# Attention and mixture-of-experts layer: two key operations on VectorE placed apart at the hand-over between batches

## What was changed

The function `key` is cut in two. Its first operation (keys plus bias, times the cosine) is issued in the step of pair 6 behind the fourth block's maxima and ahead of the third block's turn, instead of behind that turn. Its second operation (adding the rotated partner) becomes `key_added` and is issued in the step of pair 7, behind the second block's maxima and ahead of the first block's turn. The first batch, which is made ahead of the loop, keeps both in a row. The other engines' programs are unchanged.

```diff
--- before.py
+++ after.py
@@ -1033,6 +1033,8 @@
                 dve.wait_ge(proj[1], L.b1)
                 dve.scalar_tensor_tensor(out=k_rope[:], in0=src[:], scalar=b_a[:, 1:2], in1=rope[:, 0],
                                          op0=ALU.add, op1=ALU.mult).then_inc(k_read, 1)
+
+            def key_added(L):
                 dve.wait_ge(k_read, dve.snap(2 * L.b + 2))
                 dve.tensor_tensor(k_rope[0:ROPE], k_rope[0:ROPE], lat[0:ROPE], ALU.add).then_inc(k_full, 1)
 
@@ -1126,6 +1128,10 @@
                         if M is not None and M.pair == PAIRS - 1:
                             shifts(M)
                     else:
+                        if k == 3 and latents is not None:
+                            key(latents, q_bank)
+                        if k == 1 and values is not None:
+                            key_added(values)
                         turn_block(S, k - 1, O is None and S.pair < 2)
                     if k == 1 and O is not None and O.pair == PAIRS - 1:
                         residual(O)
@@ -1145,12 +1151,11 @@
                             dve.tensor_tensor(b_o[:], u_bank[:, 0:DIM], b_o[:], ALU.add).then_inc(attn_w_set, 1)
                         if O is not None and O.pair == PAIRS - 1:
                             some_stats(O, 0)
-                        if latents is not None:
-                            key(latents, q_bank)
 
             first = Item(dve, 0, 0)
             key_turned(first)
             key(first, bank[3])
+            key_added(first)
             query_turned(first)
             key_low(first)
             dve.wait_ge(m_made, 2)
```

## The program it belongs to

```python
ckv = x @ wkv_a_w + wkv_a_b
compressed_kv, k_pe = (ckv[..., :KV_LORA], ckv[..., KV_LORA:])
k_pe = k_pe.reshape(bs, seq_len, 1, ROPE)
...
k_pe = _apply_rope(k_pe, cos, sin)        # out_r = xr*c - xi*s, out_i = xr*s + xi*c
k_pe = jnp.broadcast_to(k_pe, (bs, seq_len, N_HEADS, ROPE))
...
scores = jnp.einsum('bqhd,bkhd->bhqk', qf, kf) / math.sqrt(V_HD)
probs = jax.nn.softmax(scores.astype(jnp.float32), axis=-1).astype(qf.dtype)
out = jnp.einsum('bhqk,bkhd->bqhd', probs, v)
```

## Baseline

| | |
|---|---|
| time, median of 3 | 1234.32 us (1233.88 to 1235.03) |
| the profiled execution: own time / span | 1232.11 us / 1230.2 us |
| mean granted TensorE clock of the profiled execution | 0.988 |
| PE busy | 1155.5 us (94%) |
| DVE (VectorE) busy | 969.2 us (79%) |
| ACT (ScalarE) busy | 743.6 us (60%) |
| POOL (GpSimd) busy | 753.4 us (61%) |
| maxima, L1114, DVE | x256, mean 1203 ns |
| turns, L1061, DVE | x256, mean 1234 ns |
| exponentials, L862, ACT | x512, mean 684 ns, and 198 ns to read each sum |

### Its profile

The page is one execution under the profiler, slowest core; times in us unless marked ns, Lnnn a source line. Parts: engine busy times, 40 slices in busy tenths (PEclk is TensorE's granted clock), DMA queues, the critical chain, the costliest instruction groups (busy, mean ns, idle before and its releaser), DMA issues.

```text
span 1230.2 us, 18996 instructions
## 1 busy us (share of the span) xinstructions
PE 1155.5 (94%) x5680; PEld 786.8 (64%) x5680; DVE 969.2 (79%) x1304; ACT 743.6 (60%) x1671; POOL 753.4 (61%) x568
## 2 busy tenths in 40 slices
PE   6899999999999999999999999999859999999995
PEld 4655565665556556655655665565537888888884
DVE  3687889889888988988898898889826766677764
ACT  3666667666667766676676667667724454544451
POOL 2666676766767676776767677676804534444443
PEclk9999999999999999999999999999969999999998
DMA  8378778688887878888787888878860111111011
GB/s 334 90 187 196 178 188 214 172 196 200 206 195 186 211 173 198 198 206 197 187 210 174 199 197 206 195 173 210 216 170 18 52 51 51 34 51 51 17 35 35
DMA packets 109119, 192.36 MB, mean 156 GB/s; under 512 B 30104, under 2 KB 67744, under 8 KB 108576
## 3 DMA queue, kind: packets, MB, share of 16 engines
q1 hardware_dynamic: 63456, 168.45, 54.7%
q10 hardware_dynamic: 45632, 23.55, 8.1%
HBM read 44.06 MB, written 9.44 MB: 43 GB/s over the span
## 4 chain that ended last, share of the span: by engine, by line
POOL 32%; PE 27%; issue 18%; DVE 7%; ACT 6%; SPq 5%; DMA 3%; ACTq 1%; POOLq 1%; DVEq 0%
POOL q_lo L1343 7%; POOL roped L1359 5%; POOL roped L1361 5%; POOL roped L1351 4%; POOL roped L1349 4%; SPq L339 4%; PE s_bank L642 4%; PE s_bank L643 4%; PE s_bank L644 4%; POOL u_lo L1338 3%; DVE arena L1061 3%; PE u_bank L492 3%; PE z_bank L659 1%; PE z_bank L661 1%; PE z_bank L660 1%
## 5 line engine op out<-in xcount | busy, mean ns | idle before, releaser
L862 ACT ACTIVATE arena<-s_bank,neg_max 128x512 f32<-128x512 f32 x512 | 347.0, 684 | 118.7 <-DVE neg_max L1114 113.9
L1114 DVE TENSOR_REDUCE neg_max<-s_bank 128x2 f32<-128x1024 f32 x256 | 307.9, 1203 | 59.5 <-PE s_bank L532 59.3
L1061 DVE STREAM_TRANSPOSE arena<-arena 128x1024 f32<-128x1024 f32 x256 | 316.0, 1234 | 21.8 <-DMA arena<-arena 12.1
L1343 POOL TENSOR_TENSOR q_lo<-roped,q_hi 128x512 fp32r<-128x512 f32 x128 | 169.6, 1325 | 187.5 <-ACT q_hi L795 187.5
L492 PE MATMUL u_bank<-arena,v_lat 128*64 128x512 f32 x1024 | 250.5, 611 | 19.3 <-DMA arena<-arena 19.0
L530 PE MATMUL s_bank<-k_split,q_hi 128*128 128x512 f32 x512 | 215.5, 421 | 10.5 <-POOL q_lo L1343 4.7
L532 PE MATMUL s_bank<-k_split,q_lo 128*128 128x512 f32 x512 | 201.1, 393 | 0.0
L531 PE MATMUL s_bank<-k_split,q_hi 128*128 128x512 f32 x512 | 200.5, 392 | 0.0
L1409 POOL TENSOR_TENSOR u_lo<-arena,u_hi 128x512 fp32r<-128x512 f32 x64 | 87.5, 1369 | 166.1 <-ACT u_hi L947 166.1
L492 PEld LDWEIGHTS u_bank<-arena,v_lat 128*64 128x64 f32 x1024 | 62.9, 137 | 141.2 <-issue 114.7
L530 PEld LDWEIGHTS s_bank<-k_split,q_hi 128*128 128x128 f32 x512 | 96.0, 188 | 84.5 <-POOL q_lo L1343 41.1
(11 more groups left out here) (154 smaller groups left out, 2179.8 us busy)
## 6 DMA issues: line engine op xcount, KB each, us to landing
arena<-arena SPq DMA_DIRECT2D x1024, 128.0 KB, 3.7
inv_b<-inv_scratch ACTq DMA_DIRECT2D x126, 128.0 KB, 4.1
x_t<-in_xT SPq DMA_DIRECT2D x8, 512.0 KB, 4.2
x_b<-in_x SPq DMA_DIRECT2D x8, 512.0 KB, 4.0
k_split<-k_split ACTq DMA_DIRECT2D x16, 256.0 KB, 6.3
x_scratch<-z SPq DMA_DIRECT2D x8, 512.0 KB, 3.6
x_t<-x_scratch SPq DMA_DIRECT2D x8, 512.0 KB, 4.2
x_b<-x_scratch SPq DMA_DIRECT2D x8, 512.0 KB, 3.2
```

The lines of the kernel that those rows point to most:

```text
L862: e = act.activation(probs[:, k % 2, m * SEQ:(m + 1) * SEQ], s_bank[k % 2][:, m], ACT.Exp, bias=neg_max[:, S.buf, j:j + 1], accum_out=sums ...
L1061: dve.transpose(rows[:, k // 2, 8 * (k % 2):8 * (k % 2) + 8], probs[:, k % 2].rearrange("p (a g c) -> p a g c", a=8, g=4)).then_inc(turned ...
L1114: dve.tensor_reduce(neg_max[:, S.buf, 2 * k:2 * k + 2], s_bank[k % 2][:], AX.X, ALU.max, negate=True).then_inc(rowmax[k], 1)
L1343: pool.tensor_tensor(q_lo[:, Q.buf, h], roped[:, h], q_hi[:, Q.buf, h].bitcast(F32), ALU.subtract)\
```

## Measured

Change in run time: -0.46%.

The changed kernel took 1230.45 us (median of 8, 1229.38 to 1231.27) against 1234.62 us (median of 8) for the kernel before on the same chips. The ratio is 0.9954, with a 95% interval of 0.9939 to 0.9970. The recorded range, 1228.3 to 1234.0 us, holds it.

What follows compares the result with a forecast made beforehand. TensorE is busy 94% of the span, but VectorE, running back to back, was taken to pace the seven hand-overs; 7 x 0.68 = 4.8 us off 1234.3 gave 1229.6 us, range 1228.3 to 1234.0.

Steps and rivals of the forecast that it cites:

- The first operation ahead of the turn costs and brings nothing: At the hand-over, latent product ends at 230.27 us, maxima at 230.54: first key operation should not wait, next step pays nothing more.
- The second operation's removal from ahead of the next step's first maxima carries the gain: At each hand-over, first maxima, rotated product, fourth turn with its regrouping transfer, and second maxima come 0.68 us earlier.
- The second operation is free behind the second maxima: VectorE returns to old times from the second turn; swapped keys' wait grows to about 1 us, but the lead comes back.
- The sum of 4.8 us: Whole-kernel gain over the seven hand-overs: 7 x 0.68 = 4.8 us off 1234.3.
- TensorE's 0.7 us wait for the rotated query product: TensorE's wait at 235.61 us, behind VectorE's key operations, would go: six times 0.7 = 4.3 us in the stretch shown.
- the lead of the exponentials and of TensorE: From the second turn on VectorE is back at old times, but exponentials and TensorE stay ahead by about 0.7 us.
- the place where the lead comes back: At 252.81 us TensorE waits 1.64 us more for regrouped probabilities; that transfer starts 0.68 us earlier, restoring the lead.
- The rival: First key operation waits, holding up the turn; later full key delays swapped keys' transfer, about 0.4 us each, 1237 us; slower 0.06.

## Afterwards

### Why the prediction was right

**Main cause.** At each of the seven hand-overs between batches, the end of the fourth block's turn of pair 6 starts 16 transfers that regroup the probabilities, and what the landed transfers release (the next batch's first turn on VectorE, the values' product on TensorE) comes on average 15.7 to 16.0 us later, in the kernel before, in the changed one and in six variants. The change takes one VectorE operation of 0.68 us out of the stretch ahead of that turn. The turn ended 0.73 us earlier (20.19 instead of 20.92 us behind the first maxima of pair 6's step), and the hand-over became 0.59 us shorter (43.69 instead of 44.28 us). Seven times 0.59 is 4.1 us; the kernel went from 1234.62 to 1230.45 us, ratio 0.9954 (0.9939 to 0.9970). The granted clock was 1.00 throughout the seven hand-overs of both profiles, so the clock has no part in it.

**The first operation ahead of the turn costs and brings nothing: right.** The prediction read this from 0.27 us between the end of the latent product and the end of the maxima. Afterwards the operation started 0.04 us behind the maxima, without a wait, and with it alone moved the kernel stayed where it was (ratio 0.9997, 0.9983 to 1.0011). The order of two operations that both stay ahead of the same turn leaves that turn's end alone.

**The second operation's removal from ahead of the next step's first maxima carries the gain: right.** With it alone moved, the ratio was 0.9967 (0.9956 to 0.9978). What set its worth is which operations it no longer delays, and in the kernel before VectorE was busy from the fourth block's maxima up to the fourth turn of the pair without a gap of over 0.04 us.

**The second operation is free behind the second maxima: right.** There VectorE delays the swapped keys, and TensorE waited longer for them, 5.6 us in six waits instead of 1.4 us in four, about the 1 us each that was foretold. But TensorE stops for the regrouped probabilities a moment later anyway, and that wait shrank from 9.1 to 4.9 us. With the operation cut to 8 columns there, the first wait fell to 2.1 us, the second rose to 9.1 us, and the ratio was 0.9958, that of the change. A wait that grew by 4 us cost nothing, since the later wait of the same engine gave it back.

**The sum of 4.8 us: slightly too large.** It took the whole 0.68 us for each hand-over; 0.59 us arrived. The fourth turn did come 0.73 us earlier, but the stretch from it to what the transfers release was 16.00 us instead of 15.86 in these two profiles. In the variant with only the second operation moved the same stretch took 15.70 us, so 0.14 us is within what this stretch varies from one kernel's profile to the next, and whether it has a cause of its own stays open. 4.8 us was inside the measured interval in any case (0.9939 to 0.9970 is 3.7 to 7.5 us).

**What the prediction mixed up.** It counted the gain at TensorE's 0.7 us wait for the rotated query product (4.3 us in six) and let the lead of the exponentials and of TensorE carry it onward. In these runs neither carried the gain. With the second operation between the rotated product and the fourth turn that wait was gone as well, and the kernel took 1241.41 us against 1233.23 (ratio 1.0065): the turn ended 1.24 us later than before, and each hand-over was 1.16 us longer. With an extra maximum of 0.67 us ahead of the fourth turn and the second operation cut to 8 columns in its new place, the rotated product kept its lead, the turn's end went back to 20.82 us, and the ratio was only 0.9983 (0.9968 to 0.9999). With the operation just behind the fourth turn, the second maxima came 1.56 us later than after the change and TensorE waited 7.7 us for exponentials, and the kernel still had its gain (1228.95 us, ratio 0.9957). The wait for the rotated product that ended (0.7 us) and the lead of the fourth turn (0.73 us) happen to have nearly the same size, so the sum came out about right on either count; only the second has the gain in it. The prediction had named the transfer's earlier start as the place where the lead comes back, and that is the step that the runs bear out.

**The rival did not come.** It had the first operation wait for its product and the late keys hold up the swapped keys' transfer past the regrouped data. The first didn't happen, and in the changed kernel's trace the swapped keys' product started at 251.16 us, 2.7 us ahead of the regrouped data's at 253.90.

### What to carry to other kernels

In an in-order queue an operation's price is set by what stands behind it up to the next place where the engine waits anyway. Find the operation in the queue that releases the longest chain on other engines (here a turn that releases 16 transfers, with about 15.8 us from its end to what they release in turn), and move whatever isn't needed yet to just behind it. Don't count the gain at the first wait that disappears, nor a loss at the wait that grows: follow the engine to its next wait and see whether that one moves.

### What the runs showed of the hardware

An addition on VectorE with both sources in SBUF took 0.64 to 0.72 us, or 1.80 to 2.06 us, by what GpSimd was doing when it came up. Started 0.91 us into a 2.41 us GpSimd addition it took 2.06 us and ended 0.56 us behind GpSimd's end; started beside a 1.29 us GpSimd operation it took 1.82 us and ended 0.54 us behind that one. Even over 8 columns it took 0.81 us beside GpSimd, against a median of 0.19 us in the other run. It works the other way round too: GpSimd's multiplication behind the changed kernel's addition took 1.72 to 1.75 us where its mean in the kernel before was 1.27 us, and in the kernel before it was the making of the queries' low part (`q_lo`) that took 1.72 us beside the addition. TensorE's waits for that part are 3.0 us in six in both kernels, so nothing makes this a part of the gain.

Which of the two is held up changed within one run. With the addition just behind the fourth turn, six of the seven additions started 0.014 to 0.031 us behind GpSimd's operation and took 1.80 to 1.82 us. The seventh started 0.008 us behind it, took 0.65 us, and GpSimd's took 1.80 us instead of 1.29:

```profile
236.75 1.80 POOL L1343 TENSOR_TENSOR u_lo<-u_raw,u_hi 128x512 fp32r<-128x512 f32 x1
236.75 0.65 DVE L1039 TENSOR_TENSOR k_rope<-k_rope,lat 64x512 f32<-64x512 f32 x1
```

Turns and row maxima, with one source, kept their 1.23 and 1.2 us beside the same GpSimd operations. The Trainium skill's page "SBUF — State Buffer", section "Who interferes with whom", says that a VectorE instruction with two SBUF inputs contends with a GpSimd instruction that reads SBUF, because its second input comes through the read interface that the two share. The lines above agree with it, with 2.06 us for 0.68.

So the place of such an operation decides its length as well as whom it delays. Between the rotated product and the fourth turn it met GpSimd's addition to `x_b`. Behind the second maxima of the changed kernel it started at 454.23 us, 0.16 us ahead of the end of one GpSimd operation and 0.10 us ahead of the start of the next, and took 0.71 us.
